# Attention from three 16-bit parts of q and k, stored spread in memory, with the maxima masked by VectorE alone

### What does this kernel compute?

```python
mod = (silu(c) @ wmod).reshape(8, 6, 1, -1)
sa, ca, ga, sb, cb, gb = (mod[:, i] for i in range(6))      # ga, gb clamped away from 0
h = layernorm(x) * (1 + ca) + sa
q, k, v = split(h @ W_qkv + b_qkv, 3)                       # 16 heads of 8
scores = einsum('bhqd,bhkd->bhqk', q, k) / sqrt(8)
scores = where(causal, scores, -inf)
attn = einsum('bhqk,bhkd->bhqd', softmax(scores), v) @ W_out + b_out
x = x + ga * attn
x = x + gb * mixture_of_experts(layernorm(x) * (1 + cb) + sb)
```

### What does the change do?

q and k are kept as three bf16 parts. ScalarE writes the high part, VectorE the rest in f32, ScalarE the middle part of it, VectorE the low part. Each batch's parts are stored to two tensors in device memory, spread by rows (six products of parts, 8 rows each, and a row for the maximum), with the projection's columns reordered for it. Four DMAs a slot load packed keys and queries of two heads each, with zeros in the rows of the other head, and the same packs serve the fills of the maxima and the scores, both in bf16. The cutting of keys by head masks on GpSimd and ScalarE, and the separate loads of 16-bit queries, are gone. All ten fills are masked by VectorE, with its maximum. The maxima are laid out so that one transpose takes them. The order in a slot differs. Batches 0 to 2 are stored in the projection phase, the others in the first slots of the attention.

```diff
...
 BIG, LOWEST = 1e30, 3e38
 S_ROW = HG * DK
+PIECES = 6
+KROWS = PIECES * DK
...
-def load_own_queries(sp, keep, b, g):
-
-    for j in range(HG):
-        rows = slice(S_ROW * g + DK * j, S_ROW * g + DK * (j + 1))
-        sp.dma_start(keep["q_own"][rows, g, j, :], keep["q_bf"][rows, bass.ds(b * L, L)]).then_inc(keep["q_own_in"][g], 16)
-
-
-def load_pack(sp, keep, b, g):
-
-    par, src, cols = g % 2, slice(S_ROW * g, S_ROW * (g + 1)), bass.ds(b * L, L)
-    for slot, piece in ((1, "k_hi"), (2, "k_lo"), (3, "k_hi")):
-        sp.dma_start(keep["k_pack"][S_ROW * slot:S_ROW * (slot + 1), par, :], keep[piece][src, cols]).then_inc(keep["k_in"][par], 16)
-    for slot, piece in ((1, "q_hi"), (2, "q_hi"), (3, "q_lo")):
-        sp.dma_start(keep["q_pack"][S_ROW * slot:S_ROW * (slot + 1), par, :].bitcast(F32), keep[piece][src, cols])\
-            .then_inc(keep["q_in"][par], 16)
+def load_packs(sp, keep, b, g):
+
+    cols, landed = bass.ds(b * L, L), keep["packs_in"][g]
+    for odd in range(2):
+        start, heads = QROWS * odd, slice(HG * g + odd, HG * (g + 1), 2)
+        sp.dma_start(keep["k_own"][start:start + KROWS, g, odd:HG:2, :], keep["k_rows"][:, heads, cols]).then_inc(landed, 16)
+        sp.dma_start(keep["q_pack"][start:start + QROWS, g, :, :], keep["q_rows"][:, heads, cols]).then_inc(landed, 16)
+
+
+STORED_EARLY, STORES = 3, 6
+
+
+def store_pieces(sp, keep, b):
+
+    cols, done = slice(b * L, (b + 1) * L), keep["stored"][min(b, 2)]
+    pairs = ((slice(0, 1), slice(1, 3)), (slice(1, 2), slice(1, 3)), (slice(0, 3, 2), slice(0, 2)))
+    for n, both in enumerate(pairs):
+        for which, rows in enumerate((keep["k_rows"], keep["q_rows"][0:KROWS])):
+            slots = rows.rearrange("(s r) h t -> (r h) s t", r=DK)
+            sp.dma_start(slots[:, 2 * n:2 * n + 2, cols],
+                         keep["pieces"][:, which, both[which], cols].broadcast_to([128, 2, L])).then_inc(done, 16)
...
-            pool.wait_ge(set_in, 48)
...
-            nc.gpsimd.tensor_copy(keep["above_bf"][:], keep["above"][:, L - 128:L])
             pool.wait_ge(w_in, 48)
-            nc.gpsimd.tensor_copy(keep["ident_bf"][:], ident[:])
-            with pool.Fori(0, NB) as b:
-                pool.wait_ge(hi_done, b * 2 + 1)
-                nc.gpsimd.tensor_copy(q_bf[:, bass.ds(b * L, L)], q_hi[:, bass.ds(b * L, L)]).then_inc(q_bf_done, 1)
+            nc.gpsimd.tensor_copy(wqk[:].rearrange("c w (r h) -> c w r h", r=DK),
+                                  wqkv[:, 0:2 * D].rearrange("c (w h r) -> c w r h", w=2, r=DK)).then_inc(wqk_done, 1)
...
-                load_own_queries(sp, keep, 0, g)
+                if i == 1:
+                    sp.wait_ge(c_in, 32)
+                sp.dma_start(x[:, tiles, :], io["x"][:, tiles, :]).then_inc(x_in[min(i, 2)], 16)
+            sp.wait_ge(rows_set, 3)
+            sp.dma_start(keep["q_rows"][KROWS, :, :], keep["q_pack"][0:H, :, :, :]).then_inc(rows_in, 16)
+            for odd in range(2):
+                row = QROWS * odd + KROWS
+                sp.dma_start(keep["k_own"][row:row + 1, :, odd:HG:2, :], one_rows[:]).then_inc(rows_in, 16)
+            for b in range(STORED_EARLY):
+                sp.wait_ge(lo_done, 2 * b + 2)
+                store_pieces(sp, keep, b)
+                if b == 1:
+                    sp.wait_ge(rows_in, 48)
+                    sp.wait_ge(keep["stored"][0], 16 * STORES)
+                    for g in range(G):
+                        load_packs(sp, keep, 0, g)
...
-                act.wait_ge(q_done, b + 1)
-                nc.scalar.activation(q_hi[:, cols].bitcast(F32R), q_ps[par][:], ACT.Identity,
-                                     bias=bias_qk[:, 0:1]).then_inc(hi_done, 1)
-                act.wait_ge(k_done, b + 1)
-                nc.scalar.activation(k_hi[:, cols].bitcast(F32R), k_ps[par][:], ACT.Identity,
-                                     bias=bias_qk[:, 1:2]).then_inc(hi_done, 1)
+                for which, (done, acc) in enumerate(((k_done, k_ps), (q_done, q_ps))):
+                    act.wait_ge(done, b + 1)
+                    nc.scalar.activation(hi[which][:, cols], acc[par][:], ACT.Identity,
+                                         bias=bias_qk[:, 1 - which:2 - which]).then_inc(hi_done, 1)
...
-                act.wait_ge(hi_done, 2 * b + 2)
-                nc.scalar.activation(k_bf[:, cols], k_hi[:, cols], ACT.Copy)
...
+                for which in range(2):
+                    act.wait_ge(rest_done, 2 * b + which + 1)
+                    nc.scalar.activation(mid[which][:, cols], rest[:, par, which, :], ACT.Copy).then_inc(mid_done, 1)
...
-                dve.wait_ge(hi_done, 2 * b + 1)
-                nc.vector.scalar_tensor_tensor(q_lo[:, cols].bitcast(F32R), q_ps[par][:], bias_qk[:, 0:1],
-                                               q_hi[:, cols], ALU.add, ALU.subtract)
-                dve.wait_ge(hi_done, 2 * b + 2)
-                nc.vector.scalar_tensor_tensor(k_lo[:, cols].bitcast(F32R), k_ps[par][:], bias_qk[:, 1:2],
-                                               k_hi[:, cols], ALU.add, ALU.subtract).then_inc(lo_done, 1)
-
+                if b >= 2:
+                    dve.wait_ge(lo_done, 2 * b - 2)
+                for which, acc in enumerate((k_ps, q_ps)):
+                    dve.wait_ge(hi_done, 2 * b + which + 1)
+                    nc.vector.scalar_tensor_tensor(rest[:, par, which, :], acc[par][:], bias_qk[:, 1 - which:2 - which],
+                                                   hi[which][:, cols], ALU.add, ALU.subtract).then_inc(rest_done, 1)
+
+            def low_parts(b):
+                for which in range(2):
+                    dve.wait_ge(mid_done, 2 * b + which + 1)
+                    nc.vector.tensor_tensor(lo[which][:, b * L:(b + 1) * L], rest[:, b % 2, which, :],
+                                            mid[which][:, b * L:(b + 1) * L], ALU.subtract).then_inc(lo_done, 1)
+
+            nc.vector.memset(keep["k_own"][:].rearrange("p g j n -> p (g j n)").bitcast(F32), 0.0).then_inc(rows_set, 1)
...
+                if b:
+                    low_parts(b - 1)
+            low_parts(NB - 1)
...
-            pe.wait_ge(mod_copied, 1)
...
-                    pe.wait_ge(lo_done, b - 1)
+                    pe.wait_ge(rest_done, b * 2 - 2)
                     pe.wait_ge(v_copied, b - 1)
-                nc.tensor.matmul(q_ps[par][:], wqkv[:, 0:D], hT[:, par, :], start=True, stop=True).then_inc(q_done, 1)
-                nc.tensor.matmul(k_ps[par][:], wqkv[:, D:2 * D], hT[:, par, :], start=True, stop=True).then_inc(k_done, 1)
+                nc.tensor.matmul(k_ps[par][:], wqk[:, 1, :], hT[:, par, :], start=True, stop=True).then_inc(k_done, 1)
+                nc.tensor.matmul(q_ps[par][:], wqk[:, 0, :], hT[:, par, :], start=True, stop=True).then_inc(q_done, 1)
...
-SLOT_ORDER = "a0 f t f a1 f w0 f c0 c1 f w1 f a2 f w2 f a3 f w3 f c2 c3".split()
+SLOT_ORDER = "a0 f a1 f t w0 f f c0 c1 w1 f f a2 f w2 f a3 f c2 c3 w3 f".split()
...
-        def masked_by_pe(parts):
-
-            return all(i == 1 for _, i, _ in parts)
-
...
 
+            store_pieces(sp, keep, STORED_EARLY)
             sp.wait_ge(neg_done, 1)
             load_max(0)
 
             def slot(b, g, u):
+                if isinstance(u, int) and u == 1:
+                    sp.wait_ge(keep["stored"][1], 16 * STORES)
+                if not isinstance(u, int) and g == 1:
+                    sp.wait_ge(keep["stored"][2], 16 * STORES * (NB - 2))
+                if ahead(u, 3) and not first(u, 1):
+                    sp.wait_ge(c_done, u * 2)
+                    load_packs(sp, keep, *where(b, g, 3))
                 if ahead(u, 1):
-                    if not first(u, 1):
-                        sp.wait_ge(c_done, u * 2)
-                    load_pack(sp, keep, *where(b, g, 1))
                     sp.wait_ge(neg_done, u + 2)
                     load_max((g + 1) % G)
-                if ahead(u, 4):
-                    sp.wait_ge(fill_done, u * NF + NF)
-                    load_own_queries(sp, keep, *where(b, g, 4))
+                if first(u, NB - 1 - STORED_EARLY):
+                    store_pieces(sp, keep, STORED_EARLY + 1 + u)
                 if not first(u, 1):
                     sp.wait_ge(o_copied, u)
...
-                    if masked_by_pe(parts):
-                        last = nc.vector.reduce_max(row_max[:, par, 1, parts[0][0]:parts[0][0] + 2],
-                                                    max_ps[at][:].rearrange("p (j n) -> p j n", j=2), AX.X)
-                    else:
-                        dve.sem_inc(filled, 1)
-                        for j, i, c in parts:
-                            n = 128 * (i + 1)
-                            last = nc.vector.tensor_tensor_reduce(unused[:, at, c:c + n], max_ps[at][:, c:c + n], above[:, L - n:L], 1.0,
-                                                                  -LOWEST, ALU.add, ALU.max, row_max[:, par, i, j:j + 1])
```

(120 more changed lines are left out.)

30 lines of the change are left out of this document (7 added, 23 removed).

### Where does the old version spend its time?

How to read it: one execution, slowest core, us unless ns; L and a number is a source line. 1 busy time by engine, 2 the same in 40 slices (tenths; PEclk the granted TensorE clock), 3 DMA queues, 4 the chain that set the end, 5 groups by cost and what they waited for, 6 DMA issues and landing times. The chain is left out here.

```text
span 699.1 us, 15667 instructions
## 1 busy us (share of the span) xinstructions
PE 584.3 (84%) x4085; PEld 411.1 (59%) x4086; DVE 499.2 (71%) x1492; ACT 444.8 (64%) x802; POOL 357.6 (51%) x580
## 2 busy tenths in 40 slices
PE   3778999999999999999865671369999999999930
PEld 2443555555555555555464561358888888888820
DVE  6977888788888888888117898948766666666627
ACT  2662888888888888887721684635555555555534
POOL 6120666666666666665517300046677777666420
PEclk9995999999999999999986555669999999999975
DMA  5100122222222222222287940011111111111149
GB/s 162 29 3 23 51 78 82 78 81 79 81 79 80 80 79 79 78 78 79 75 220 201 338 137 1 0 31 47 46 46 46 44 46 43 47 46 46 39 115 260
DMA packets 52885, 56.84 MB, mean 81 GB/s; under 512 B 8576, under 2 KB 34560, under 8 KB 52848
## 3 DMA queue, kind: packets, MB, share of 16 engines
q1 hardware_dynamic: 46144, 43.80, 22.1%
q0 software_dynamic: 4640, 9.38, 4.9%
q10 hardware_dynamic: 2064, 3.21, 1.8%
HBM read 24.97 MB, written 17.50 MB: 61 GB/s over the span
## 5 line engine op out<-in xcount | busy, mean ns | idle before, releaser
L451 DVE CUSTOM_DVE_ANT_0 b_unused<-b_max_ps,above 128x512 f32<-128x512 f32 (+2 forms) x384 | 186.0, 512 | 55.5 <-PE b_max_ps L478 50.3
L642 POOL TENSOR_SCALAR_AFFINE_SELECT b_probs<-b_probs 128x256 f32<-128x256 f32 (+1 forms) x320 | 109.3, 361 | 124.9 <-ACT b_probs L592 91.2
L592 ACT ACTIVATE b_probs<-b_ab_ps 128x1024 f32<-128x1024 f32 x128 | 131.1, 1027 | 25.0 <-PE b_ab_ps L506 22.9
L478 PE MATMUL b_max_ps<-k_bf,q_own 128*128 (+4 forms) x512 | 131.9, 314 | 6.4 <-DVE b_row_max L451 4.3
L1254 POOL DMA_INDIRECT d_h<-h_rows,src x71 | 69.0, 971 | 88.6 <-POOLq L675 66.2
L506 PE MATMUL b_ab_ps<-q_pack,b_k_own 128*128 128x512 f32 (+2 forms) x384 | 97.0, 361 | 0.6 <-ACT b_probs L592 0.6
L536 PE MATMUL b_o_ps<-b_probs,v_aug 128*32 128x512 f32 (+3 forms) x1024 | 95.5, 447 | 1.2 <-POOL b_probs L642 1.1
L1260 POOL DMA_INDIRECT y_rows<-d_y,dst x71 | 70.1, 988 | 46.8 <-DVE d_y L1428 43.2
L478 PEld LDWEIGHTS b_max_ps<-k_bf,q_own 128*128 128x128 bf16 x512 | 42.6, 98 | 83.9 <-DVE b_row_max L451 71.5
L1414 DVE TENSOR_TENSOR d_g<-d_silu,d_ps 128x512 f32<-128x512 f32 x71 | 48.8, 688 | 45.6 <-ACT d_silu L1363 28.7
L506 PEld LDWEIGHTS b_ab_ps<-q_pack,b_k_own 128*128 128x128 f32 x384 | 69.2, 194 | 13.4 <-issue 2.2
(11 more groups left out here) (213 smaller groups left out, 1111.3 us busy)
## 6 DMA issues: line engine op xcount, KB each, us to landing
sums<-out_T SPq DMA_DIRECT2D x32, 256.0 KB, 2.0
k_pack<-k_hi SPq DMA_DIRECT2D x64, 64.0 KB, 2.0
q_pack<-q_hi SPq DMA_DIRECT2D x64, 64.0 KB
w_lo<-in_w_T SPq DMA_DIRECT2D x4, 1024.0 KB, 9.3
a_x<-in_x SPq DMA_DIRECT2D x4, 512.0 KB, 8.6
q_own<-q_bf SPq DMA_DIRECT2D x128, 8.0 KB
k_pack<-k_lo SPq DMA_DIRECT2D x32, 64.0 KB, 1.9
q_pack<-q_lo SPq DMA_DIRECT2D x32, 64.0 KB
```

Of the source, the lines that this page charges most:

```text
L451: last = nc.vector.tensor_tensor_reduce(unused[:, at, c:c + n], max_ps[at][:, c:c + n], above[:, L - n:L], 1.0, -LOWEST, ALU.add, ALU.max, ...
L478: last = nc.tensor.matmul(bank[:, c:c + 128 * (i + 1)], q_own[:, gv, j, i * 128:(i + 1) * 128], k_bf[:, bass.ds(bv * L, 128 * (i + 1))], s ...
L592: nc.scalar.activation(probs[:, g % 2, j // 2, 1024 * (j % 2):1024 * (j % 2 + 1)], ab_ps[:, 1024 * (j % 2):1024 * (j % 2 + 1)], ACT.Exp, s ...
L642: nc.gpsimd.affine_select(out=p, in_=p, pattern=pattern, compare_op=ALU.is_ge, fill=0.0, base=0, channel_multiplier=-1).then_inc(masked, 1)
```

### What were the times without the change?

| | us |
|---|---|
| time, median of 3 runs | 698.86 (698.09 to 699.15) |
| the profiled execution's own time | 700.99 |
| its span in the profile | 699.1 |
| PE busy | 584.3 (84%) |
| PE weight loads busy | 411.1 (59%) |
| DVE busy | 499.2 (71%) |
| ACT busy | 444.8 (64%) |
| POOL busy | 357.6 (51%) |

### What happened to the run time?

Run time went down by 2.3%.

The changed kernel takes 682.34 us (median of 4 runs, 682.10 to 684.58) against 699.0 us before: ratio 0.977, interval 0.975 to 0.979. The forecast was 683 us. The profiled execution took 684.58 us.

The account below looks back on a forecast made before the run. The prediction took TensorE, with the fills VectorE waits for, to bound the slot before and VectorE after. Sum: 698.9 - 28 (loop) + 9 (projections) + 3 (stores) = 683 us, range 668 to 699.

Parts of the forecast that it names:

- TensorE, with the fills that VectorE waits for, sets the slot: Steady attention loop: TensorE busy 8.6 us of an 8.7 us slot, ScalarE 7.3 and VectorE 7.0, so TensorE bounds it.
- the masking of keys off the path: Attention slots: key masking leaves GpSimd and ScalarE; claimed to be off the limiting path, with no gain counted.
- The mask products are worth 0.77 us a slot: Attention loop, TensorE: removing 17.7 us of mask products from 23 slots was to free 0.77 us each.
- Three transposes are worth 0.3 us, the scores' weight loads 0.4 us: Attention slot, TensorE: dropping three of four transposes saves 0.3 us; 16-bit score weight loads, overlapping matmuls, save about 0.4.
- VectorE becomes the limit at about 7.3 us, and the slot 7.8 us: Attention slot after the change: TensorE near 7.2 us, VectorE limiting at about 7.3, with handshakes a slot of 7.8 us.
- the 28 forecast: Attention loop: 0.9 us saved per slot over 31 slots, 28 us gained.
- The projections cost 9 us: Projections, VectorE nearly full: 16 added passes near 746 ns make 12 us, idle time hides 3, so 9 us later.
- Stores delay the early slots by 3 us: Early attention slots: storing the pieces to memory ahead of the first loads was to delay them about 3 us.
- the costs ahead of the loop: Before the attention loop: 9 us for the projections and 3 us for the stores, 12 us for start and stores.

### Why the prediction came out right, and where its steps were wrong

**The main cause.** TensorE works its instructions off in order, and this sequence, with the waits inside it, sets the length of a slot (the work on one group of four heads); the change took time out of it. Two parts gave most: one transpose of 16 rows for the maxima in place of four of 4 rows, and 16-bit scores in place of fp32r ones. (The scores meant here are the exact ones; the 16-bit ones from which VectorE takes the row maxima ahead of them, ten pieces a slot in two banks in turn, are called fills.) With the four transposes and the 4-row negation put back, the changed kernel took 691.59 us in place of 682.34; with fp32r scores put back, 689.54. In the changed kernel these two parts are worth 9.3 and 7.2 us. Alone in the kernel before, each gave about 5 us (ratios 0.992 and 0.991), and masking by VectorE alone gave 3 us (0.996). The loop, from the first slot's copy of weighted values to the last one's, fell from 266.5 to 246.5 us, the regular slot from 8.79 to 8.26 us.

**What lost time again.** Two parts of the change work against it. With the products of TensorE that add the mask in two of ten fills put back, the changed kernel took 677.77 us, and with the old order of a slot 677.39 us, so these cost 4.6 and 5.0 us; both put back together was not run. Where VectorE masks, two passes of 422 ns, each with a read of 83 ns, stand in the place of one of 693 ns in the run with mask products. By the code, the fill behind the third head's scores waits for just these maxima. From the start of those scores to the start of this fill it took 0.70 us in a slot of the changed kernel, and 0.58 us with mask products:

```profile
205.95 0.60 PE L510 MATMUL b_ab_ps<-q_pack,k_own 128*128 128x512 bf16 x3
206.65 0.39 PE L489 MATMUL b_max_ps<-k_own,q_pack 128*128 128x384 bf16 x2
```

```profile
204.09 0.60 PE L521 MATMUL b_ab_ps<-q_pack,k_own 128*128 128x512 bf16 x3
204.67 0.39 PE L497 MATMUL b_max_ps<-k_own,q_pack 128*128 128x384 bf16 x2
```

That the longer maxima make this wait is read from the code and the two timelines; no run isolated it. The new order of a slot ends one wait and lengthens another: in 200 us TensorE's weight loads waited 72.7 us for maxima with it and 52.8 us without, while the transposes' wait for ScalarE, 14.3 us without it, is gone.

**The prediction, step by step.**

- "TensorE, with the fills that VectorE waits for, sets the slot": right in the main. ScalarE's load doesn't count in the regular slot of the changed kernel (with 1.1 us of ScalarE passes a slot put back it stayed at 8.26 us). Only at the attention's end, in the last three intervals, did these passes cost 2.2 us, which the forecast left out when it put the masking of keys off the path; GpSimd's share of that masking was not tried.
- "The mask products are worth 0.77 us a slot": wrong. That was busy time. In the queue they held TensorE for 0.29 us, and with VectorE masking all in the kernel before the slot fell by 0.11 us (8.79 to 8.68). The timeline of the kernel before shows a mask product of 0.22 us with the next instruction starting 0.05 us after it began:

```profile
202.64 0.22 PE L481 MATMUL b_max_ps<-above_bf,ident_bf 128*128 128x128 bf16 x1
202.69 0.27 PE L478 MATMUL b_max_ps<-k_bf,q_own 128*128 x1
202.80 0.22 PE L481 MATMUL b_max_ps<-above_bf,ident_bf 128*128 128x128 bf16 x1
```

  Matmuls overlap, so a mean duration is no price. The distance between starts is nearer, but a wait further on can take back what the queue gives, as fills took 0.18 of the 0.29 us here. The Trainium skill warns of the busy share of the whole engine (Perfetto Trace Analysis, section Identifying the Most-Contended Engine: it is not a good measure of how close TensorE is to its roofline). By that rule, the 99.19 of 100 us that TensorE was busy before didn't prove it full; the trace agrees, since 0.87 us a slot came out of its queue and it stayed busy 97.58 of 100.
- "Three transposes are worth 0.3 us, the scores' weight loads 0.4 us": close. Starts show 0.23 and 0.35 us, and putting them back lengthened the slot by 0.32 and 0.20 us.
- "VectorE becomes the limit at about 7.3 us, and the slot 7.8 us": wrong. VectorE's load came out near the forecast (86.59 of 100 us, 7.2 us a slot), but it is not the limit: with 0.8 us of it a slot left out (the four maxima of 128 columns) the time was 682.68 us, and the slot didn't move. TensorE's sequence still set it, with its hand-offs to VectorE: the fills held TensorE 0.35 us longer. The loop so gave 20 us in place of the 28 forecast.
- "The projections cost 9 us": mis-sized. The added passes are about as long as forecast (16 of 685 ns, against 746), and from the first modulation to ScalarE's last pass the phase took 38.9 us in place of 33.6. But it began 4.1 us sooner, which the forecast left out: VectorE now normalizes the first batch ahead of its wait for the modulation vectors, TensorE transposes it ahead of the same wait, and the second load of x waits for the weights of the modulation. The timelines of ScalarE, before and after:

```profile
7.96 0.21 ACT L160 ACTIVATE a_csil<-a_c_T 128x8 f32<-128x8 f32 x1 [2.84 <-DMA a_wmod<-in_wmod]
...
15.66 0.78 ACT L175 ACTIVATE a_hT<-a_ps,mod 128x512 f32<-128x512 f32 x1 [5.92 <-PE a_ps L285]
...
67.32 1.02 ACT L592 ACTIVATE b_probs<-b_ab_ps 128x1024 f32<-128x1024 f32 x1 [5.47 <-PE b_ab_ps L506]
```

```profile
5.88 0.21 ACT L170 ACTIVATE a_csil<-a_c_T 128x8 f32<-128x8 f32 x1 [0.57 <-DMA a_wmod<-in_wmod]
...
11.56 0.78 ACT L185 ACTIVATE a_hT<-a_ps,mod 128x512 f32<-128x512 f32 x1 [3.55 <-PE a_ps L303]
...
69.68 1.02 ACT L589 ACTIVATE b_probs<-b_ab_ps 128x1024 f32<-128x1024 f32 x1 [6.70 <-PE b_ab_ps L510]
```

  The first exponential came 2.4 us later. Of the 4.1 us, 2.1 are seen at the first line of each: the pass that waits for the modulation's weights (a_wmod) starts at 5.88 in place of 7.96 us. The rest comes behind it; no move was tried by itself.
- "Stores delay the early slots by 3 us": not seen. The copies of the values start at 85.93, 94.18 and 102.43 us, 8.25 us apart from the first on, while the stores run.

So the forecast of 683 us met 682.34 by luck, because two errors cancelled: the gain was 8 us smaller than forecast, and the costs ahead of the loop some 10 us smaller (2.0 against 12; what follows the loop took 1.7 us more, which the forecast did not have). The engine that sets the slot before was named rightly; what sets it afterwards and most sizes were not.

**Open.** The parts done alone in the kernel before shorten the loop by 4.2 us (masks), 3.4 (one transpose) and 5.2 (narrow scores), 12.8 of the 20.0, though the mask part loses in the changed kernel. So the parts don't add up; what is left must lie in parts not run alone (the key masking taken from GpSimd, the loads) or in their meeting. One such meeting shows. In the kernel before, the transposes' weight loads waited 6.7 us in 200 for ScalarE's exponentials; with VectorE masking all it was 10.2, with one transpose 12.9, with narrow scores 14.1, so part of what each freed was spent there. In the changed kernel this wait is gone, and it is the new order that removes it, not the missing key copies: with the old order put back, and no copies, it was 14.3 us, and with ScalarE passes like the copies put back in the new order it did not appear. TensorE's weight loads also waited 4.1 us in 200 for GpSimd before and not at all after; what that is worth was not tried.

### What carries over to other kernels?

Price an instruction of TensorE by the distance from its start to the next start, not by its busy time: 219 ns of a mask product were 0.07 us in the queue. Removing it gave no slot of these runs more than that, and often less: 0.33 us of transposes a slot, taken out of the kernel before, shortened its slot by less than 0.1 us in the middle of the loop, because the queue then waited for ScalarE; in the changed kernel the same part was worth 0.32 us. When a change has several parts, put each back by itself even if the sum is a gain: here two parts of a change that gained 17 us each lost about 5 us. In a ring of two banks, look at which hand-off the in-order engine waits for; relieving the other engine elsewhere (0.8 us a slot) moved nothing.

### What was not expected of the hardware?

Four transposes of 4 rows held TensorE's queue 0.53 us in the changed kernel and one of 16 rows 0.21 us, though both move the same maxima. A weight load of 128x128 took 191 ns in fp32r and 98 ns in bf16, and with fp32r scores put back these cost 0.93 us more of the queue a slot, of which the fills gave back 0.74.
